# Attention and gated FFN on eight cores: inverse softmax sums spread by TensorE transposes, six named PSUM banks, and new instruction orders

## The chip, the cores and the metric

The kernel runs on all 8 cores of one Trainium2 chip. Each core computes 256 of the 2048 tokens (a quarter of one batch entry) and computes the keys and values of its whole batch entry itself, so no data passes between cores. The metric is the device time of the slowest core in microseconds. Times of this document are of that kind, or, where a trace is read, microseconds from the start of the span of one profiled execution.

## The reference

```python
xn = layernorm(x)                                   # x: 2 x 1024 x 512
q, k, v = split(xn @ w_qkv.T)                       # 16 query heads, 4 key/value heads, D = 128
q, k = layernorm(q)*qn_g + qn_b, layernorm(k)*kn_g + kn_b
q, k = rope(q), rope(k)                             # each k, v head serves 4 query heads
w = softmax(causal(q @ k.T / sqrt(D)))
s = (w @ v) @ w_o.T
f = (silu(xn @ Wg.T) * (xn @ Wu.T)) @ Wd.T          # W = (int32 - 128) * scale per row, hidden 1408
out = x + s * silu(f)
```

## The kernel before

Every float32 product is made of three passes over pairs of rounded numbers, a high and a low part (`PASSES`): high by high, high by low, low by high. So each operand is written twice: ScalarE (ACT) casts the high part, and VectorE (DVE) or GpSimd (POOL) subtracts it from the source for the low part.

The work of each engine is a list of named steps in `PE_ORDER`, `ACT_ORDER`, `DVE_ORDER`, `POOL_ORDER` and `SP_ORDER`. Each engine takes its list strictly in order, and each step waits on semaphores for its inputs and for the buffers it writes. SP's queue issues every DMA. The steps, by stage:

- Keys and values. For each of 8 token blocks n: `x` loads it; `xstat`, `xrstd` and `xnorm` normalise it; `xturn` transposes it on TensorE (PE); `xhi` and `xlo` make the two parts; `K` and `V` are 12 matmuls each (L854). The weights come by `kvw0` to `kvw7` (the first four for keys), `kvhi`, and `kwlo` on DVE or `vwlo` on POOL. Keys then go through `stat`, `rstd`, `nbias`, `norm`, `cross`, `rot`, `turn`, `hi`, `lo`.
- Scan. All FFN weight tiles are also loaded through a ring of three buffers (`scan0` to `scan16`), and ACT squares and sums them. `judge`, `count` and `wide` turn this into one number: whether the integer weights need a low part. PE and DVE load it into a register and branch on it. With these inputs it is zero, so the arm without low parts of the FFN weights runs.
- FFN. For each of 11 hidden chunks: `gu` (16 matmuls, L887), `silu`, `mul`, `hhi`, `hlo`, `down` (4 matmuls, L900). The first queries are made here too: `Q0.0` and `Q0.1`, 12 matmuls each (L865).
- Attention, for key head k = 0 to 3 and two query tiles: scores `S` (L914), `least` (masked copy and row minimum, DVE L788), `exp` with the row sum (ACT), transposes `T` (L926), `thi` and `tlo`, then `PV` (L941). `a` (L803) multiplies the accumulated PV by the inverse row sums; `ahi` and `alo` split it, and `O` (L954, L958) multiplies by w_o. `w37` to `w64` are the weights of Q and O, cast by `whi` and split by `wlo`.

The inverse sums lie on partitions, one per query, but `a` needs them along the free axis on all partitions. So POOL takes the power -1 (`linv`, L557), SP writes four columns to DRAM (`row`, L476), and SP reads them back to all partitions with a broadcast (`spread`, L483). Both wait in SP's list among the weight loads.

PSUM has six working banks: up to the first scores they are handed round in turn, after that three belong to Q, S and `turn`, two to T and one to the PV accumulator, so the first PV of a tile waits for `a` of the tile before.

In PE's list only the FFN steps stand in the two arms of the branch, the arm with low parts first. The arm without them is reached by a jump over it. All attention steps stand once, behind the join.

## Time and profile before

| | us |
|---|---|
| median of 3 runs | 250.36 |
| lowest and highest | 248.63, 256.85 |
| span of the profiled execution, slowest core (7) | 244.1 |
| spans of the eight cores | 235.9 to 244.1 |

The span goes from the first to the last instruction that the profile shows; the device time has some microseconds around it (the median is 6.3 us above the span, the lowest 4.5 us). A wait in square brackets, or behind the bar, is idle time of that engine, with the instruction that ended it. Matmuls are pipelined and their ends are modelled, so the busy time of PE overstates single instructions that overlap.

### The profile page before, as it was taken

What the parts mean: (1) busy time and instruction counts of PE and PEld (TensorE: products, weight loads), DVE (VectorE), ACT (ScalarE), POOL (GpSimd) and SP (SyncE); (2) the same over time, 40 slices, a digit from 0 to 9 for tenths busy, and PEclk for the clock granted to TensorE, in tenths of its full rate; (3) what the DMA queues carried; (4) which work ended last, traced back from release to release, by engine and by line L of the source; (5) the groups of instructions that cost most, each with busy time, mean ns of one, the idle gap of its engine ahead of it and who ended that gap; (6) DMA issues with size and microseconds to landing.
All of it is one profiled execution on the core that took longest, in us unless ns stands there. A gap on an engine that the chain in (4) does not pass through costs nothing.

```text
span 244.1 us, 3906 instructions; the slowest of 8 cores (235.9 to 244.1 us)
## 1 busy us (share of the span) xinstructions
PE 214.7 (88%) x1158; PEld 180.3 (74%) x1158; DVE 177.4 (73%) x476; ACT 168.6 (69%) x358; POOL 156.6 (64%) x173
## 2 busy tenths in 40 slices
PE   7466999998949959999998899998869999699993
PEld 7344888887839948997887787786658887588882
DVE  2718899999855984547976984888574878995543
ACT  2535998998868927896997744885751788676430
POOL 4336539968496872499847947768693688934230
PEclk9995999999999998999999999999997999999999
DMA  6999999889159660924307500618002531011202
GB/s 151 261 167 336 332 249 307 261 295 257 59 133 355 181 244 7 331 71 145 139 3 208 136 4 0 177 40 195 22 0 55 163 122 53 0 46 45 86 3 86
DMA packets 20760, 34.93 MB, mean 143 GB/s; under 512 B 3584, under 2 KB 4352, under 8 KB 20736
## 3 DMA queue, kind: packets, MB, share of 16 engines
q1 hardware_dynamic: 20736, 34.64, 48.1%
q8 instruction: 12, 0.20, 0.3%
q14 instruction: 12, 0.10, 0.2%
HBM read 34.09 MB, written 0.54 MB: 142 GB/s over the span
## 4 chain that ended last, share of the span: by engine, by line
PE 41%; DVE 18%; DMA 14%; issue 9%; POOL 7%; ACT 5%; SPq 4%; DVEq 0%; ACTq 0%; POOLq 0%
PE work L854 10%; DMA w_raw<-in_wo 7%; PE y_ps L954 6%; PE work L914 6%; PE work L941 6%; DMA xin<-in_x 4%; DVE rot L741 3%; PE work L865 3%; PE y_ps L958 3%; PE work L926 2%; DMA lrow<-l_rows 2%; POOL twist L540 2%; PE work L872 2%; DVE stats L725 2%; ACT pT L652 2%
## 5 line engine op out<-in xcount | busy, mean ns | idle before, releaser
L548 POOL TENSOR_TENSOR w_low<-w_raw,w_high 128x512 fp32r<-128x512 f32 x32 | 42.1, 1337 | 12.8 <-ACT w_high L617 12.8
L854 PE MATMUL work<-kv_high,xT 128*128 128x512 f32 x128 | 36.3, 416 | 4.6 <-DVE xq L714 4.5
L797 DVE TENSOR_TENSOR pT<-work,pT 128x512 fp32r<-128x512 f32 (+3 forms) x48 | 25.4, 553 | 15.3 <-ACT pT L652 15.0
L941 PE MATMUL work<-pT,values 128*128 128x512 f32 (+3 forms) x144 | 31.3, 356 | 4.0 <-DVE lrow L803 3.2
L652 ACT CAST pT<-work 128x512 fp32r<-128x512 f32 (+3 forms) x48 | 21.9, 481 | 15.7 <-PE work L926 15.0
L854 PEld LDWEIGHTS work<-kv_high,xT 128*128 128x128 f32 x128 | 24.2, 197 | 10.3 <-DVE xq L714 5.5
L914 PE MATMUL work<-keys,q 128*128 128x512 f32 (+3 forms) x144 | 29.8, 350 | 0.1
L941 PEld LDWEIGHTS work<-pT,values 128*128 128x128 f32 x144 | 23.4, 189 | 8.3 <-DVE lrow L803 3.9
L645 ACT ACTIVATE pbuf<-pbuf,least 128x128 f32<-128x128 f32 (+7 forms) x32 | 24.8, 780 | 6.7 <-DVE least L792 4.1
L788 DVE CUSTOM_DVE_ANT_0 pbuf<-work,hide 128x512 f32<-128x512 f32 (+3 forms) x48 | 25.0, 551 | 5.4 <-PE work L914 5.2
L594 ACT ACTIVATE rot<-work,nbias,rstd 128x128 f32<-128x128 f32 x64 | 25.1, 471 | 3.2 <-DVE nbias L735 3.1
L914 PEld LDWEIGHTS work<-keys,q 128*128 128x128 f32 x144 | 22.5, 188 | 3.0 <-DVE least L788 1.1
L617 ACT CAST w_high<-w_raw 128x512 fp32r<-128x512 f32 x32 | 19.4, 625 | 3.8 <-DMA w_raw<-in_wo 2.7
L562 POOL TENSOR_TENSOR aT<-lrow,aT 128x512 fp32r<-128x512 f32 x8 | 12.4, 1554 | 14.9 <-ACT aT L658 14.9
L926 PE MATMUL work<-ident,pbuf 128*128 128x128 f32 x144 | 21.1, 274 | 0.1
L865 PE MATMUL work<-w_high,xq 128*128 128x512 f32 x64 | 18.7, 415 | 2.7 <-DVE keys L748 2.7
L581 ACT ACTIVATE scan<-scan,minus_center 128x1024 f32<-128x1024 int32 (+1 forms) x17 | 19.4, 1152 | 2.0 <-DMA scan<-in_wu 1.5
L744 DVE TENSOR_TENSOR rot<-rot,twist 128x512 f32<-128x512 f32 x16 | 18.0, 1125 | 3.0 <-POOL twist L544 2.5
L926 PEld LDWEIGHTS work<-ident,pbuf 128*128 128x128 f32 x144 | 16.9, 140 | 3.5 <-DVE pT L797 0.9
L725 DVE BATCH_NORM_STATS2 stats<-work 128x6 f32<-128x128 f32 x64 | 14.2, 282 | 6.8 <-PE work L865 6.0
L540 POOL TENSOR_TENSOR twist<-rot,k_tables 128x256 f32<-128x256 f32 x16 | 13.9, 890 | 6.4 <-DVE k_tables L696 6.3
L854 PE MATMUL work<-kv_low,xT 128*128 128x512 f32 x64 | 17.8, 402 | 0.0
(104 smaller groups left out, 470.5 us busy)
## 6 DMA issues: line engine op xcount, KB each, us to landing
w_raw<-in_wq SPq DMA_DIRECT2D x16, 256.0 KB, 4.8
w_raw<-in_wo SPq DMA_DIRECT2D x16, 256.0 KB, 4.5
scan<-in_wg SPq DMA_DIRECT2D x11, 256.0 KB, 5.2
scan<-in_wu SPq DMA_DIRECT2D x11, 256.0 KB, 5.1
scan<-in_wd SPq DMA_DIRECT2D x11, 256.0 KB, 4.9
xin<-in_x SPq DMA_DIRECT2D x8, 256.0 KB, 5.9
kv_raw<-in_wkv SPq DMA_DIRECT2D x8, 256.0 KB, 6.9
lrow<-l_rows SPq DMA_DIRECT2D x8, 256.0 KB, 3.9
```

The lines of the kernel that those rows point to most:

```text
L548: pool.tensor_tensor(w_place(i, "low"), w_place(i, "raw"), w_place(i, "high"), ALU.subtract).then_inc(w_low_done, 1)
L581: act.activation(here.bitcast(F32), here, ACT.Square, bias=minus_center[:, :], scale=1.0, accum_out=squares[:, n:n + 1]).then_inc(scanned, 1)
L594: last = act.activation(rot[:, r % ROT_RING, h * D:(h + 1) * D], src[:, h * D:(h + 1) * D], ACT.Identity, bias=nbias[:, r % 2, h:h + 1], s ...
L645: act.activation(here, here, ACT.Exp, bias=least[:, n, 0:1], scale=-1.0, accum_out=lsum[:, n:n + 1]).then_inc(exp_done, 1)
L652: act.copy(pT[:, n % PT_RING, 0, 0:width], t_ps[:, n % T_RING, 0:width]).then_inc(p_high_done, 1)
L788: dve.tensor_tensor_reduce(weights(k, u, start // P, width // P), bank(("S", a))[:, 0:width], mask, 1.0, HIDDEN, ALU.add, ALU.min, accum_o ...
L797: dve.tensor_tensor(pT[:, n % PT_RING, 1, 0:width], t_ps[:, n % T_RING, 0:width], pT[:, n % PT_RING, 0, 0:width], ALU.subtract).then_inc(p ...
L854: last = pe.matmul(here, xT[:, n % XT_RING, xp, c, :], (kv_high, kv_low)[wp][:, of, c, :], start=c == 0 and xp == wp == 0, stop=c == KC - ...
L865: last = pe.matmul(here, xq[:, xp, c, tile * P:(tile + 1) * P], w_part(i, wp), start=c == 0 and xp == wp == 0, stop=c == KC - 1 and xp == 1)
L914: last = pe.matmul(here[:, 0:width], q[:, (k * TILES + tile) % Q_RING, qp, unit].rearrange("p h n -> p (h n)"), keys[:, k, kp, first:first ...
L926: last = pe.transpose(t_ps[:, n % T_RING, at * P:(at + 1) * P], weights(k, u, j, 1), ident[:, :])
L941: last = pe.matmul(a_ps[:, QUAD * P - width:], values[:, j, vp, k * D:(k + 1) * D], pT[:, n % PT_RING, pp, 0:width], start=j == 0 and vp = ...
```

## The change

1. Spread of the inverse sums. `row` and `spread` and the DRAM tensor are gone. `linv` is a DVE reciprocal of 128x4. A new PE step `lw` transposes each of the four columns, broadcast to 128x128, into a PSUM bank (4 transposes per tile, 8 tiles), and a new ACT step `lc` copies the bank to `attended` (128x512). `a`, `ahi` and `alo` work on that buffer; `ahi` and `alo` now read and write plain rows, where they read with a stride of four elements.
2. PSUM. Each step that takes a bank names it in PE's list (`K0@2`), and waits for the step that held that bank before; T, PV and `lw` share the six banks with the rest.
3. Constants. The four norm vectors, broadcast by four DMAs from 512 B rows, come as one load of 128x512, issued behind `rope`. The mask, `s_gate`, `s_up` and `s_down` come as one load (`consts0`) behind the last scan. The rope tables hold cosine and sine instead of cosine and both signs of sine (512 KB and 128 KB instead of 768 and 192).
4. Branch. In PE and DVE both arms hold all later steps up to the end, and the arm without low parts stands first. The program jumps over the other arm at its very end.
5. `least` for the second piece takes the minimum of the first as its start, so 16 `tensor_tensor` of 128x1 on DVE (L792) are gone.
6. All five lists have new orders. `g0` and `g1` (silu of the FFN's output on ACT) move from ahead of the first `exp` to the third head and to the end; `turn3` and `turn4` move behind the branch.

```diff
-                    dve.wait_ge(l_in[kq % L_RING], 16 * (kq // L_RING + 1))
-                    dve.tensor_tensor(attended(kq), a_ps.rearrange("p (u n) -> p u n", u=QUAD), attended(kq), ALU.mult).then_inc(a_done, 1)
+                    dve.wait_ge(spread_copied, kq + 1)
+                    here = by_unit(attended[:, kq % A_RING])
+                    dve.tensor_tensor(here, bank(("PV", (k, tile, 0))).rearrange("p (u h n) -> p u h n", u=QUAD, h=REP), here, ALU.mult).then_inc(a_done, 1)
+                if kind == "linv":
+                    dve.wait_ge(exp_done, (kq + 1) * QUAD)
+                    dve.reciprocal(linv[:, at], lsum[:, at]).then_inc(linv_done, 1)
...
+                if kind == "lw":
+                    pe.wait_ge(linv_done, kq + 1)
+                    for u in range(QUAD):
+                        column = linv[:, kq * QUAD + u:kq * QUAD + u + 1]
+                        last = pe.transpose(here[:, u * P:(u + 1) * P], column.to_broadcast([P, P]), ident[:, :])
+                    last.then_inc(spread, 1)
...
+                if kind == "lc":
+                    if kq >= A_RING:
+                        act.wait_ge(a_low_done, kq - A_RING + 1)
+                    act.wait_ge(spread, kq + 1)
+                    act.copy(by_unit(attended[:, kq % A_RING]), bank(("lw", a)).rearrange("p (u h n) -> p u h n", u=QUAD, h=REP)).then_inc(spread_copied, 1)
...
-                    for i, name in enumerate(("qg", "qb", "kg", "kb")):
-                        sp.dma_start(rows[:, i, :], t[name].rearrange("(o d) -> o d", o=1).to_broadcast([P, D])).then_inc(rows_in, 16)
+                    sp.dma_start(rows[:, :, :], t["norms"]).then_inc(rows_in, 16)
...
-            with pe.If_ne(has_low, 0):
-                for step in ffn:
+            with pe.If_eq(has_low, 0):
+                for step in after:
+                    tensor_step(*step, low_weights=False)
+            with pe.Else():
+                for step in after:
                     tensor_step(*step)
```

The head of two of the lists, before and after:

```diff
-xturn0 xturn1 xturn2 K0 K1 V0 xturn3 V1 xturn4 V2 K2 V3 V4 xturn5 turn0 K3
+xturn0@0 xturn1@1 K0@2 xturn2@3 K1@4 V0@5 V1@0 xturn3@1 K2@3 V2@5 K3@0 xturn4@1
...
-x0 x1 x2 kvw0 kvw1 kvw2 kvw3 kvw4 kvw5 norms0 x3 kvw6 kvw7 scan0 scan1
+x0 x1 x2 kvw0 kvw1 kvw2 kvw3 kvw4 kvw5 kvw6 x3 x4 kvw7 scan0 x5 scan1 rope0 norms0
```

DVE near the start of the program, before. `BN_STATS x_stats` is `xstat3`, the statistics of the fourth token block; the pair `xT`, `xq` ahead of it is `xlo0`, and the two pairs behind it are `xlo1` and `xlo2`.

```order
L756 TENSOR_TENSOR kv_low<-kv_raw,kv_high 128x512
L707 TENSOR_SCALAR xin<-xin,x_moments,x_rstd 128x512 x2
L756 TENSOR_TENSOR kv_low<-kv_raw,kv_high 128x512 x3
L713 TENSOR_TENSOR xT<-work,xT 128x512
L714 TENSOR_TENSOR xq<-work,xq 128x4x32
L700 BN_STATS x_stats<-xin 128x6
L702 COPY touched<-x_stats 128x1
L703 BN_AGGR x_moments<-x_stats 128x2
L713 TENSOR_TENSOR xT<-work,xT 128x512
L714 TENSOR_TENSOR xq<-work,xq 128x4x32
```

The same place after. `BN_STATS stats` in the last row is `stat0`, on the first keys.

```order
L699 TENSOR_SCALAR xin<-xin,x_moments,x_rstd 128x512 x2
L748 TENSOR_TENSOR kv_low<-kv_raw,kv_high 128x512 x2
L705 TENSOR_TENSOR xT<-work,xT 128x512
L706 TENSOR_TENSOR xq<-work,xq 128x4x32
L748 TENSOR_TENSOR kv_low<-kv_raw,kv_high 128x512 x2
L699 TENSOR_SCALAR xin<-xin,x_moments,x_rstd 128x512
L705 TENSOR_TENSOR xT<-work,xT 128x512
L706 TENSOR_TENSOR xq<-work,xq 128x4x32
L705 TENSOR_TENSOR xT<-work,xT 128x512
L706 TENSOR_TENSOR xq<-work,xq 128x4x32
L717 BN_STATS stats<-work 128x6 x4
```

`xlo1` and `xlo2` stood behind `xstat3` and now stand ahead of it; `stat0` does too.

PE at its branch, before: the last V, the load of the number, the branch. The row behind the branch belongs to the arm with low parts, over which the program jumps.

```order
L854 MATMUL work<-kv_high,xT 128x512 x4
L854 MATMUL work<-kv_low,xT 128x512 x4
L854 MATMUL work<-kv_high,xT 128x512 x4
L970 TENSOR_LOAD wide
L971 COMPARE_AND_BRANCH
L887 MATMUL work<-xq,w_high 128x256 x2
```

The same place after. `any_wide` is `count0`, and `ident,rot` is `turn2`.

```order
L854 MATMUL work<-kv_high,xT 128x512 x4
L876 MATMUL work<-any_wide,ones 128x1
L872 MATMUL work<-ident,rot 128x128 x4
L969 TENSOR_LOAD wide
L970 COMPARE_AND_BRANCH
L887 MATMUL work<-xq,w_high 128x256 x48
```

`count0` moved from ahead of the last V to behind it, and the row behind the branch is now the one that runs.

PE between the scores of the first key head and its first PV, before. `ident,pbuf` rows are T, `xq` rows are Q1.0 and Q1.1.

```order
L926 MATMUL work<-ident,pbuf 128x128 x7
L865 MATMUL work<-w_high,xq 128x512 x4
L865 MATMUL work<-w_low,xq 128x512 x4
L865 MATMUL work<-w_high,xq 128x512 x4
L926 MATMUL work<-ident,pbuf 128x128 x3
L865 MATMUL work<-w_high,xq 128x512 x4
L865 MATMUL work<-w_low,xq 128x512 x4
L865 MATMUL work<-w_high,xq 128x512 x4
L926 MATMUL work<-ident,pbuf 128x128 x8
```

The same place after. `ident,linv` is `lw0`.

```order
L921 MATMUL work<-ident,pbuf 128x128 x7
L865 MATMUL work<-w_high,xq 128x512 x4
L865 MATMUL work<-w_low,xq 128x512 x4
L865 MATMUL work<-w_high,xq 128x512 x4
L921 MATMUL work<-ident,pbuf 128x128 x2
L865 MATMUL work<-w_high,xq 128x512 x4
L865 MATMUL work<-w_low,xq 128x512 x4
L865 MATMUL work<-w_high,xq 128x512 x4
L941 MATMUL work<-ident,linv 128x128 x4
L921 MATMUL work<-ident,pbuf 128x128
L933 MATMUL work<-pT,values 128x512 x3
L921 MATMUL work<-ident,pbuf 128x128 x4
```

The four transposes of `lw0` stand ahead of the fourth T and the first PV, and the first PV stands ahead of the second tile's transposes.

## Rows read from the trace of the kernel before

**Rows 1.** span and mean granted clock of two of the eight cores.

```profile
core 0: 237.5 us, clock 0.983
core 7: 244.1 us, clock 0.972
```

**Rows 2.** the page of core 7, busy time of each engine.

```profile
PE 214.7 (88%) x1158; PEld 180.3 (74%) x1158; DVE 177.4 (73%) x476; ACT 168.6 (69%) x358; POOL 156.6 (64%) x173
```

**Rows 3.** core 7 by stage: us, PE busy, PEclk, DMA share, GB/s.

```profile
20.60:68.30 47.70, 46.98 (x214) 0.95 0.82 254
71.65:115.85 44.20, 41.20 (x265) 0.96 0.60 192
115.85:240.10 124.25, 115.24 (x625) 0.99 0.26 75
```

**Rows 4.** waits of PE, core 7: releaser, us in total, times, longest.

```profile
PE work L854 <- DVE xq L714: 4.5, 1, 4.5
PE work L887 <- issue: 3.4, 1, 3.4
PE work L941 <- DVE lrow L803: 3.2, 3, 1.7
PE work L865 <- DVE keys L748: 2.7, 1, 2.7
PE work L872 <- DVE rot L744: 2.6, 2, 2.0
PE work L872 <- DVE least L788: 2.3, 1, 2.3
```

**Rows 5.** core 7 in 2 us stretches; last columns PEclk, DMA share, GB/s.

```profile
12.00:14.00 2.00, 1.88 (x9) 1.25 (x8) 1.00 (x3) 1.83 (x5) 2.00 (x2) 1.00 0.91 54
22.00:24.00 2.00, 2.00 (x6) 1.55 (x5) 1.97 (x14) 1.69 (x3) 1.71 (x3) 0.50 1.11 390
```

**Rows 6.** DVE of core 7 in order of time: start us, us, instruction [idle before].

```profile
12.71 0.28 DVE L714 TENSOR_TENSOR xq<-work,xq 128x128 fp32r<-128x128 f32 x1
18.82 0.69 DVE L700 BATCH_NORM_STATS2 x_stats<-xin 128x6 f32<-128x512 f32 x1 [5.82 <-DMA xin<-in_x]
```

**Rows 7.** PE of core 7 in order of time.

```profile
10.86 1.17 PE L854 MATMUL work<-kv_high,xT 128*128 128x512 f32 x4
20.62 3.78 PE L854 MATMUL work<-kv_high,xT 128*128 128x512 f32 x8 [4.53 <-DVE xq L714]
27.03 1.18 PE L854 MATMUL work<-kv_high,xT 128*128 128x512 f32 x4
32.17 1.98 PE L854 MATMUL work<-kv_high,xT 128*128 128x512 f32 x8
71.65 5.98 PE L887 MATMUL work<-xq,w_high 128*128 128x256 f32 x48 [3.37 <-issue]
```

**Rows 8.** PE of core 0 in order of time.

```profile
20.86 1.18 PE L854 MATMUL work<-kv_high,xT 128*128 128x512 f32 x4
67.37 7.49 PE L887 MATMUL work<-xq,w_high 128*128 128x256 f32 x48 [2.38 <-issue]
```

**Rows 9.** DVE of core 7 behind its own branch.

```profile
68.07 0.69 DVE L748 TENSOR_TENSOR keys<-work,keys 128x512 fp32r<-128x512 f32 x1 [1.19 <-issue]
```

**Rows 10.** groups of instructions on core 7 by form: busy us, mean ns, idle before.

```profile
L803 DVE TENSOR_TENSOR lrow<-work,lrow 128x512 f32<-128x512 f32 x8 | 8.7, 1082 | 1.7 <-DMA lrow<-l_rows 1.1 <-PE work L941 0.6
L557 POOL TENSOR_TENSOR linv<-lsum,minus_one 128x4 f32<-128x4 f32 x8 | 8.5, 1066 | 6.8 <-ACT pbuf L645 6.8
L652 ACT CAST pT<-work 128x512 fp32r<-128x512 f32 x24 | 13.6, 590 | 5.8 <-PE work L926 5.2 <-PE work L941 0.3
L645 ACT ACT_TABLE_LOAD x1 | 1.3, 1283 | 0.0
```

**Rows 11.** eight transposes in a row on PE of core 7.

```profile
228.06 1.03 PE L926 MATMUL work<-ident,pbuf 128*128 128x128 f32 x8
```

**Rows 12.** DMA issues of core 7: count, KB each, us to landing.

```profile
out_x<-gate SPq DMA_DIRECT2D x2, 256.0 KB, 2.0
```

More of the change, by code:

```diff
@@ new lines @@
+PE_ORDER, BANK = order_in_banks("""
+xturn0@0 xturn1@1 K0@2 xturn2@3 K1@4 V0@5 V1@0 xturn3@1 K2@3 V2@5 K3@0 xturn4@1 xturn5@2 V3@4 V4@5 V5@1 turn0@2 K4@3
+xturn6@4 xturn7@5 K5@2 V6@4 turn1@5 K6@1 K7@0 V7@4 count0@3 turn2@5 branch0 gu0@3 gu1@2 gu2@3 down0 gu3@2 gu4@3 down1
+down2 turn3@4 turn4@2 Q0.0@3 Q0.1@1 down3 gu5@0 gu6@5 gu7@4 turn5@0 down4 gu8@5 turn6@2 turn7@3 down5 down6 gu9@4
+gu10@5 turn8@0 down7 down8 S0.0.0@2 S0.1.0@1 S0.2.0@3 S0.3.0@4 turn9@0 down9 down10 S0.4.0@5 S0.4.1@0 S0.5.0@2
@@ L140 @@
-""")
+xstat0 xstat1 xstat2 xnorm0 xnorm1 kwlo0 kwlo1 xlo0 kwlo2 kwlo3 xnorm2 xlo1 xlo2 stat0 xstat3 xstat4 xstat5 xnorm3
+stat1 xnorm4 vlo0 nbias0 vlo1 xlo3 nbias1 tables0 tables1 xnorm5 tables2 stat2 vlo2 xlo4 xlo5 scale0 nbias2 rot0
+xstat6 xstat7 stat3 vlo3 vlo4 xnorm6 xnorm7 lo0 stat4 xlo6 xlo7 nbias3 vlo5 rot1 rot2 nbias4 stat5 tables3 vlo6 stat6
+tables4 lo1 nbias5 judge0 wide0 rot3 rot4 fork0 mul0 stat7 mul1 mul2 tables5 rot5 vlo7 mul3 mul4 nbias6 nbias7 stat8
+stat9 lo2 lo3 nbias8 nbias9 mul5 mul6 rot6 lo4 rot7 mul7 mul8 rot8 lo5 lo6 lo7 mul9 lo8 mul10 rot9 lo9 least0.0.0
@@ L145 @@
[L145 to L148 removed]
+xrstd0 xrstd1 xrstd2 vwlo0 vwlo1 vwlo2 vwlo3 xrstd3 xrstd4 rstd0 rstd1 xrstd5 cross0 rstd2 cross1 xrstd6 xrstd7 cross2
@@ L171, in last_use, with until @@
-def last_use(bank, uses):
-    return max((n for n, step in enumerate(uses) if WORK_BANK[step] == bank), default=None)
-WORK_BEFORE = {step: last_use(WORK_BANK[step], WORK_USES[:n]) for n, step in enumerate(WORK_USES)}
-LENT = {bank: last_use(bank, WORK_USES) for bank in range(WORK_RING, WIDE_RING)}
+w41 w42 w43 w44 xown0 w45 w46 w47 w48 w49 w50 w51 w52 w53 w54 w55 w56 w57 w58 w59 w60 w61 w62 w63 w64 store0 store1
+""")
+def until(steps, kind):
+    at = [step[0] for step in steps].index(kind)
+    return steps[:at], steps[at + 1:]
@@ L179, in pieces @@
+IN_BANKS = [step for step in PE_ORDER if step in BANK]
+HELD_BEFORE = {step: next((other for other in reversed(IN_BANKS[:n]) if BANK[other] == BANK[step]), None) for n, step in enumerate(IN_BANKS)}
 def pieces(u):
@@ L343, in bank @@
         def bank(step):
-            return work[:, WORK_BANK[step], :]
+            return work[:, BANK[step], :]
         def by_head(ap):
@@ L811, in vector_step @@
                     dve.tensor_tensor(gate[:, i, :], gate[:, i, :], x_own[:, i, :], ALU.add).then_inc(result_done, 1)
-            before, ffn, after = split_order(DVE_ORDER, ("flo",))
+            before, after = until(DVE_ORDER, "fork")
             for step in before:
@@ L818, in _ @@
             dve.reg_load(has_low, wide[0:1, 0:1])
-            with dve.If_ne(has_low, 0):
-                for step in ffn:
+            with dve.If_eq(has_low, 0):
+                for step in after:
                     vector_step(*step)
             with dve.Else():
-                for step in ffn:
-                    if step[0] != "flo":
-                        vector_step(*step)
+                lows = 0
+                for step in after:
+                    while lows < LOWS_BEFORE.get(step, 0):
+                        vector_step("flo", (FFN_PLACES[lows],))
+                        lows += 1
+                    vector_step(*step)
             dve.end_ifs()
-            for step in after:
-                vector_step(*step)
         @block.tensor
@@ L931, in tensor_step @@
                     width = len(t_units(tile, j)) * P
-                    if n == 0:
-                        pe.wait_ge(v_low_done, BLOCKS)
-                        wait_work(pe, LENT[WIDE_RING - 1])
-                    if j == 0 and k + tile > 0:
-                        pe.wait_ge(a_done, k * TILES + tile)
+                    pe.wait_ge(v_low_done, BLOCKS)
+                    out_t = bank((kind, (k, tile, 0)))
                     pe.wait_ge(p_high_done, n + 1)
@@ L964, in _ @@
                 pe.matmul(y_ps[:, 0, 0:P], ident[:, :], ident[:, :], start=True, stop=True)
-            before, ffn, after = split_order(PE_ORDER, ("gu", "down"))
+            before, after = until(PE_ORDER, "branch")
             for step in before:
```

313 lines of the change are left out of this document (142 added, 171 removed).

## The prediction

> **What bounds the kernel now.** I read the cores first. The slowest is core 7 with 244.1 us, while core 0 needs 237.5 us at nearly the same clock [rows 1]. The median of the runs shown, 250.36 us, is 6.3 us above the profiled span. I make the sum against the span of 244.1 us and put the same 6.3 us on top.
>
> The page of core 7 has TensorE (PE) busy for 88% of the span, VectorE (DVE) for 73%, ScalarE (ACT) for 69% and GpSimd (POOL) for 64% [rows 2]. By stage, PE is busy 46.98 of 47.70 us in the second part of keys and values, 41.20 of 44.20 us in the FFN, and 115.24 of 124.25 us in attention [rows 3]. So the end is set by PE's own list, and a change can win only what PE stands idle, what it does at half clock, and what it does in instructions that go away. The third of these is negative here, since instructions are added.
>
> PE's waits on core 7 are few and have names [rows 4]: 4.5 us in keys and values for `xlo1` (DVE L714), 3.4 us at the branch, 2.7 us ahead of Q0, and in attention 3.2 us for `a` (DVE L803), 2.6 us for `rot` and 2.3 us for `least`. That is 18.7 us together.
>
> The first wait has a cost behind it. DVE ended `xlo0` at 12.99 us and stood idle for 5.82 us, because `xstat3` waited for the load of x3; `xlo1` stood behind it [rows 6]. PE stood for 4.53 us until 20.62 us, and the 8 matmuls that followed took 3.78 us, where the granted clock was 0.50, so 1.2 GHz [rows 5, 7]. And x3 was late because the DMA engines were busy without moving much: 54 GB/s at a DMA share of 0.91 between 12 and 14 us, beside 390 GB/s from 22 to 24 us [rows 5]. Just ahead of x3, SP had issued the four broadcast loads of the norm vectors. On core 0 the first matmul of V1 came at 20.86 us; on core 7 at 27.03 us [rows 7, 8]. The first FFN matmul came at 67.37 us on core 0 and at 71.65 us on core 7. So of a lead of 6.17 us at V1, 4.28 us was left at the branch. The rest was lost to other waits in between, since ACT with the scans and DVE are nearly full there too.
>
> **The change part by part.**
>
> Start of keys and values. `xlo1` and `xlo2` no longer stand behind `xstat3`, and the norm loads no longer stand ahead of x3. K0 can start about when it did, at 10.9 us [rows 7]. K0, K1, V0 and V1 are 48 matmuls. At full clock 8 take 1.98 us [rows 7], so 48 take 11.9 us, and V1 ends at about 22.9 us. That leaves no time for the low parts of the value weights on POOL to be late, against which stands the overlap that the modelled ends count twice. Before, V1 ended on core 7 at about 30.0 us (27.03 plus 12 matmuls). The lead at V1 is 7.1 us. I let survive what survived between core 0 and core 7: 4.28/6.17, which is 0.69. That makes **-4.9 us**. The bounds are 0 (all given back to the scans) and -7.1.
>
> Less work ahead of the branch. `turn3` and `turn4` move behind it. Eight transposes take 1.03 us [rows 11], so this is -1.0 us ahead of the branch and +1.0 us behind it, together zero. On ACT two casts of queries' and keys' kind and two weight casts, about 0.6 us each (the form of 590 ns) [rows 10], move behind the last scan, which is 2.4 us; DVE loses two `rot` pairs and one `stat` ahead of `wide`. ACT and DVE are what held core 0 back, so I take a bit more than half of 2.4: **-1.5 us**. The bounds are 0 and -2.4.
>
> Branch. PE stood for 3.37 us on core 7 and 2.38 us on core 0 [rows 7, 8]; DVE, which jumps over a much shorter arm, stood for 1.19 us [rows 9]. In the new program PE falls through to the arm that runs. It pays the load of the number, and because `count0` now comes behind the last V, also the way from PE to DVE and back, of which `turn2` (half of 1.03 us) covers a part. I take 1.2 + 0.7 = 1.9 us: **-1.5 us**. The bounds are +1 (the answer comes late and the jump costs the same) and -2.2 (as on DVE). The Trainium skill's page Runtime: NRT & Kernel Launch, section Instruction fetch mechanics, says that a taken branch to a page outside the prefetched window forces a fetch before execution goes on. The difference between PE and DVE in these rows agrees.
>
> End of the program. DVE and PE now jump over the other arm at the end. The jump costs up to 3.4 us on the engine, and beside it lies the store of the result with 2.0 us [rows 12]. So it costs between 0 and 1.4 us: **+0.5 us**.
>
> FFN. The 2.7 us ahead of Q0 came from a bank whose holder (`lo` of the keys) was late. Banks are now named, but Q0 also comes earlier in the list. I take half: -1.3 us, bounds 0 and -2.7. Against it stands that the weight loads have about 9 us less of a lead in front of the same DMA queue, where they were issued with the end of V: +0.7. Together **-0.6 us**.
>
> Attention. The added transposes of `lw` are 8 x 4 = 32. By the row of eight transposes in 1.03 us they cost 32 x 0.129 = 4.1 us on PE, all on the path [rows 11]. No row shows a transpose of a broadcast column; the nearest are these, and I take their price. Below, 0.09 us each would make 2.9 us; above, the doubled price 8.2 us. The wait for `a`, 3.2 us, goes away, since the PV accumulators have a bank of their own kind: -3.2 us. Of the waits for `rot` and `least`, 4.9 us, I take half: -2.4 us. Sum: **-1.5 us**, bounds +4 and -5. ACT gets 8 copies `lc` (0.59 us each, 4.7 us) and two more table loads of 1.28 us; `ahi` no longer reads with a stride. POOL loses 8 `linv` of 1.07 us, and DVE the 16 small minima. ACT's 4.7 + 2.6 us are spread over 124 us in which it is not the fullest engine; if the table loads by `g0` were to lie on the path they would cost 2.6 us. `g1` at the end lies beside the last PV steps.
>
> The sum: -4.9 - 1.5 - 1.5 + 0.5 - 0.6 - 1.5 = -9.5 us. The span would be 234.6 us, and the time 250.4 - 9.5 = 240.9 us. That is 3.8% less.
>
> **The rivals.**
>
> A. The start is not faster in the DMA engines. The Trainium skill's page DMA: Bandwidth & Descriptors, Specifications, puts the smallest transfer at line rate at 512 B, and by it the broadcast rows of 512 B would have been harmless. The row of 54 GB/s at a share of 0.91 speaks against that [rows 5]; for it speaks that the scans' first loads were in the queue as well. As a mechanism of this kernel: x3 and the last value weights land as late as before, near 19 us, so V0 begins at 20.6 us as before. Only K1's last matmuls and the half clock are won, about 2 us instead of 7.1 at V1, so -1.4 instead of -4.9. The time would be 244.4 us. Or the lead is there and the scans' ring gives all of it back: 245.8 us. Chance 0.17.
>
> B. More is won. All of 7.1 us survives and PE's waits in attention go entirely: -2.2 - 2.5 more, 236 us. Chance 0.13.
>
> C. The new chain stands in PE's list. `lw` waits for `linv` on DVE, which stands behind `tlo` and `least` steps. Behind `lw` wait T and PV in PE's list, and `lc` sits in ACT's list ahead of `thi` steps on which PV waits. Before, the 3.2 us show that the slow way through DRAM was nearly hidden, so there is more to lose than to win. The gain without it is 9.5 us over 8 tiles: at 1.2 us of standing per tile it is gone, and at 1.8 us per tile the kernel is slower by 2%. At 2 us per tile, the time is 257 us; POOL's and SP's share of the wait no longer exists, which speaks against it. Chance 0.09.
>
> D. It doesn't do what it says: the waits only change names, and the end is where it was, at 250 us. PE is 88% busy and each wait removed may meet the next one. Chance 0.10.
>
> E. The forecast: 237.5 to 244. Chance 0.51.
>
> **How the numbers follow.** The predicted time is 240.5 us, the sum rounded down a little because only its start, and not the rest, has its bound near. About 2% of the time is what a measurement of this kernel can tell from no change, so the limits are 245.4 and 255.4 us. Faster by over 2%: E and B, 0.64, and a bit more than half of A, 0.10, together 0.74. Slower by over 2%: most of C and a little of D, 0.09. The same: 0.17. The range of 233 to 249 us leaves out C, half of D and the far end of B, about 2 in 10.
>
> **What would show it.** In the profile of the changed kernel, step by step: no wait of several microseconds on `xlo1`, a DMA rate of about 300 GB/s from 12 to 16 us, and V1 at its end by 23 us; the first FFN matmul between 62 and 66 us on all cores, and a smaller spread between them; an idle time of 1 to 2.5 us behind the branch; the first scores near 107 us; 32 transposes at about 0.13 us each; and a sum of PE's waits in attention below 5 us. The prediction is wrong if the first FFN matmul comes after 68 us, if `lw` or the first T behind it shows waits of more than 1 us in most tiles, or if ACT's `thi` is found late behind `lc` or a table load.

## The result and the profile after

| | before | changed |
|---|---|---|
| median, us | 253.61 | 230.49 |
| lowest and highest | 248.63, 259.93 | 229.32, 232.85 |
| slowest core of the profiled execution | 244.1 (core 7) | 227.9 (core 2) |

The times are those of four runs each. In some executions the cores of a die show a lower granted clock and the time is longer; the ratio, 0.921 with a 95% interval from 0.906 to 0.936, compares the runs without this, here called undisturbed, whose medians are 249.5 and 229.7 us. So the changed kernel is faster. The direction was forecast. The size was not: the forecast was 240.5 us, and 230.49 us lies 2.5 us below the range. Runs of the kernel before scatter over 11 to 17 us in every series and those of the changed kernel over 3.5 us.

The cores of the changed kernel, which answer to [rows 1], all lie within 3.2 us (two of eight shown):

```profile
core 2: 227.9 us, clock 0.991
core 4: 224.7 us, clock 0.998
```

From the page: the busy line of core 2, which answers to [rows 2], and the granted clock in 40 slices.

```profile
PE 212.3 (93%) x1190; PEld 181.1 (79%) x1190; DVE 165.2 (72%) x464; ACT 171.5 (75%) x369; POOL 141.2 (62%) x164
...
PEclk9799999999999999999999999999999999999999
```

And the same row of the page of before, core 7:

```profile
PEclk9995999999999998999999999999997999999999
```

TensorE works for 2.4 us less than before, although 32 transposes were added, and its span is 16.2 us shorter. So most of the gain is time in which it stood. The dips of the clock behind the start (the 5, the 8 and the 7 of before) are gone: each had come behind a wait of 2 to 4.5 us.

TensorE's waits on core 2, which answer to [rows 4] (in total, times, longest, in us):

```profile
PE work L840 <- DVE xin L699: 4.5, 2, 2.8
PE y_ps L963 <- POOL ident L489: 1.5, 1, 1.5
PE work L872 <- DVE values L744: 0.9, 1, 0.9
PE work L876 <- DVE any_wide L654: 0.7, 1, 0.7
PE work L887 <- ACT w_high L594: 0.5, 1, 0.5
PE work L865 <- POOL w_low L533: 0.5, 1, 0.5
PE work L933 <- DVE pT L789: 0.5, 1, 0.5
PE work L933 <- ACT pT L633: 0.5, 1, 0.5
PE work L921 <- ACT rot L574: 0.4, 1, 0.4
```

The first two rows are the start of the program, up to 11 us, where the kernel before also stood (core 7: 3.2 and 1.5 us for the same steps). Of the others none reaches 1 us. The waits for `xlo1`, for `lo` ahead of Q0, for `a`, and that of 3.4 us at the branch are not there.

Stretches of core 2, as in [rows 3]: the FFN, then the first scores to the end of the last matmul (columns: stretch, us, busy us and instructions of PE, PEld, DVE, ACT and POOL, granted clock, DMA share, GB/s).

```profile
63.51:103.66 40.15, 38.45 (x260) 34.70 (x261) 24.00 (x62) 37.65 (x81) 30.85 (x37) 1.00 0.73 212
103.66:224.00 120.34, 117.65 (x669) 99.89 (x667) 87.90 (x248) 88.42 (x196) 73.14 (x69) 1.00 0.21 64
```

Single rows of TensorE on core 2: the end of V1 and the start of the next step, the `count` and the first FFN matmul, the first scores and what now stands behind them, and `lw0` with its successor.

```profile
22.27 1.07 PE L854 MATMUL work<-kv_high,xT 128*128 128x512 f32 x4
23.18 0.60 PE L840 MATMUL work<-ident,xin 128*128 128x128 f32 x4
...
62.12 0.35 PE L876 MATMUL work<-any_wide,ones 128*128 128x1 f32 x2 [0.70 <-DVE any_wide L654]
...
63.51 2.75 PE L887 MATMUL work<-xq,w_high 128*128 128x256 f32 x21 [0.54 <-ACT w_high L594]
...
103.66 2.07 PE L913 MATMUL work<-keys,q 128*128 128x128 f32 x12
105.57 0.60 PE L872 MATMUL work<-ident,rot 128*128 128x128 f32 x4
105.92 2.11 PE L900 MATMUL y_ps<-w_high,hT 128*128 128x512 f32 x8
107.87 3.31 PE L913 MATMUL work<-keys,q 128*128 128x384 f32 x18
...
118.93 0.60 PE L941 MATMUL work<-ident,linv 128*128 128x128 f32 x4
119.37 0.27 PE L921 MATMUL work<-ident,pbuf 128*128 128x128 f32 x1
```

One trap is in these rows. The first scores mark the end of the FFN stage, but 12 score matmuls now stand ahead of the last `turn` and `down` steps. So 2.30 us of FFN work (105.57 to 107.87, on core 2) lie behind the mark, and the stages are to be corrected by that. The first starts of the FFN matmuls and of the scores on each core, as means over the eight cores of the two profiled executions:

| us, mean of 8 cores | before | changed | difference | corrected |
|---|---|---|---|---|
| start to the first FFN matmul | 70.1 | 62.7 | -7.4 | -7.4 |
| to the first scores | 44.4 | 39.9 | -4.5 | -2.2 |
| to the end of the span | 126.0 | 123.7 | -2.3 | -4.6 |
| span | 240.5 | 226.3 | -14.2 | -14.2 |

### The profile page after: what moved, and what is told of

Its sections match the earlier page's. It is cut to its first block, busy times and chain, and to the rows that moved or that the text cites. A ratio compares the mean times of both kernels' runs of the same rounds, so it can differ in the third digit from the quotient of the medians.

```text
span 227.9 us, 3994 instructions; the slowest of 8 cores (224.7 to 227.9 us)
## 1 busy us (share of the span) xinstructions
PE 212.3 (93%) x1190; PEld 181.1 (79%) x1190; DVE 165.2 (72%) x464; ACT 171.5 (75%) x369; POOL 141.2 (62%) x164
## 4 chain that ended last, share of the span: by engine, by line
PE 63%; DMA 13%; DVE 10%; POOL 3%; ACT 3%; issue 3%; SPq 3%; DVEq 0%; ACTq 0%; POOLq 0%
PE work L913 11%; PE work L854 10%; PE work L933 8%; PE work L865 7%; PE y_ps L953 7%; DMA xin<-in_x 6%; PE work L887 5%; PE work L921 4%; DMA w_raw<-in_wq 4%; DMA scan<-in_wu 4%; PE y_ps L957 3%; PE y_ps L900 3%; PE work L872 3%; POOL w_low L533 2%; DVE nbias L727 2%
## 5 line engine op out<-in xcount | busy, mean ns | idle before, releaser
L533 POOL TENSOR_TENSOR w_low<-w_raw,w_high 128x512 fp32r<-128x512 f32 x32 | 41.1, 1306 | 20.5 <-ACT w_high L597 20.5
L854 PE MATMUL work<-kv_high,xT 128*128 128x512 f32 x128 | 34.2, 401 | 0.0
L789 DVE TENSOR_TENSOR pT<-work,pT 128x512 fp32r<-128x512 f32 (+3 forms) x48 | 24.2, 547 | 7.5 <-ACT pT L633 7.4
L913 PE MATMUL work<-keys,q 128*128 128x512 f32 (+3 forms) x144 | 28.1, 345 | 0.0
L633 ACT CAST pT<-work 128x512 fp32r<-128x512 f32 (+3 forms) x48 | 20.8, 492 | 2.2 <-PE work L921 1.8
L782 DVE CUSTOM_DVE_ANT_0 pbuf<-work,hide 128x512 f32<-128x512 f32 (+3 forms) x32 | 17.4, 570 | 3.1 <-PE work L913 3.0
L525 POOL TENSOR_TENSOR twist<-rot,k_tables 128x256 f32<-128x256 f32 x16 | 12.7, 815 | 10.7 <-DVE k_tables L688 7.2
L865 PE MATMUL work<-w_high,xq 128*128 128x512 f32 x64 | 17.6, 400 | 0.0
L513 POOL TENSOR_TENSOR rstd<-veps,minus_half 128x4 f32<-128x4 f32 x16 | 16.5, 1029 | 1.3
L541 POOL TENSOR_TENSOR aT<-attended,aT 128x512 fp32r<-128x512 f32 x8 | 10.8, 1354 | 9.8 <-ACT aT L645 9.8
## 6 DMA issues: line engine op xcount, KB each, us to landing
w_raw<-in_wq SPq DMA_DIRECT2D x16, 256.0 KB, 3.8
w_raw<-in_wo SPq DMA_DIRECT2D x16, 256.0 KB, 3.4
scan<-in_wg SPq DMA_DIRECT2D x11, 256.0 KB, 4.2
scan<-in_wu SPq DMA_DIRECT2D x11, 256.0 KB, 4.5
scan<-in_wd SPq DMA_DIRECT2D x11, 256.0 KB, 5.0
xin<-in_x SPq DMA_DIRECT2D x8, 256.0 KB, 4.6
kv_raw<-in_wkv SPq DMA_DIRECT2D x8, 256.0 KB, 7.2
w_raw<-in_wg SPq DMA_DIRECT2D x6, 256.0 KB, 6.6
```

Of the source, the lines that this page charges most:

```text
L533: pool.tensor_tensor(w_place(i, "low"), w_place(i, "raw"), w_place(i, "high"), ALU.subtract).then_inc(w_low_done, 1)
L633: act.copy(pT[:, n % PT_RING, 0, 0:width], bank(("T", a))[:, 0:width]).then_inc(p_high_done, 1)
L789: dve.tensor_tensor(pT[:, n % PT_RING, 1, 0:width], bank(("T", a))[:, 0:width], pT[:, n % PT_RING, 0, 0:width], ALU.subtract).then_inc(p_l ...
L854: last = pe.matmul(here, xT[:, n % XT_RING, xp, c, :], (kv_high, kv_low)[wp][:, of, c, :], start=c == 0 and xp == wp == 0, stop=c == KC - ...
L865: last = pe.matmul(here, xq[:, xp, c, tile * P:(tile + 1) * P], w_part(i, wp), start=c == 0 and xp == wp == 0, stop=c == KC - 1 and xp == 1)
L913: last = pe.matmul(here[:, 0:width], q[:, (k * TILES + tile) % Q_RING, qp, unit].rearrange("p h n -> p (h n)"), keys[:, k, kp, first:first ...
```

## The experiments

Twelve kernels, each with 4 to 10 runs, in three series. The table has the median of all runs and that of the undisturbed ones (one to nine), and the same three stages, uncorrected, as means over the cores of each profiled execution. The kernel before ran in each series; its medians were 251.5, 252.8 and 255.6 us, undisturbed 247.4 (one run), 251.4 and 245.8 us (one run).

The changed kernel itself did not run in these series. In the six kernels derived from it whose edit leaves the start alone, V1 ended 0.6 to 1.5 us later than in the changed kernel's own trace, in the mean of the cores. So differences of 1 or 2 us against it show nothing, and a part is better priced by the stage in which its edit acts than by the median.

| kernel | median, us | undisturbed | lowest, highest | to FFN | FFN | to the end |
|---|---|---|---|---|---|---|
| before | 253.6 | 249.5 | 248.6, 259.9 | 70.1 | 44.4 | 126.0 |
| b_norms | 253.3 | 251.4 | 250.2, 254.5 | 68.9 | 44.0 | 133.9 |
| b_xlo | 249.5 | 247.3 | 245.8, 256.0 | 70.7 | 44.4 | 124.9 |
| b_both | 253.4 | 252.8 | 251.3, 254.4 | 69.6 | 44.4 | 132.4 |
| b_arms | 252.8 | 247.5 | 247.5, 254.5 | 67.3 | 45.9 | 128.0 |
| b_lo5 | 251.4 | 249.3 | 248.5, 254.8 | 70.9 | 42.6 | 130.6 |
| changed | 230.5 | 229.7 | 229.3, 232.9 | 62.7 | 39.9 | 123.7 |
| a_norms | 237.7 | 237.6 | 237.2, 239.3 | 67.9 | 40.1 | 123.9 |
| a_swap | 239.0 | 239.0 | 237.5, 239.6 | 70.6 | 40.2 | 123.4 |
| a_g | 234.2 | 234.2 | 232.1, 235.1 | 63.5 | 40.5 | 126.2 |
| a_pv | 247.0 | 246.8 | 246.3, 247.4 | 63.9 | 40.1 | 138.4 |
| a_banks | 248.0 | 247.8 | 246.9, 256.4 | 64.2 | 40.2 | 139.6 |
| a_dram | 260.1 | 260.0 | 259.7, 265.0 | 64.4 | 40.2 | 150.3 |
| a_dram2 | 265.7 | 265.7 | 264.9, 268.7 | 63.9 | 39.9 | 156.7 |

**The start, in the kernel before.** b_norms loads the norm vectors as one plain block behind `rope`; b_xlo moves two steps; b_both does both.

```diff
-xlo0 xstat3 xlo1 xlo2
+xlo0 xlo1 xlo2 xstat3
...
-x0 x1 x2 kvw0 kvw1 kvw2 kvw3 kvw4 kvw5 norms0 x3 kvw6 kvw7 scan0 scan1 x4 x5 rope0 scan2
+x0 x1 x2 kvw0 kvw1 kvw2 kvw3 kvw4 kvw5 x3 kvw6 kvw7 scan0 scan1 x4 x5 rope0 norms0 scan2
```

> The kernel before, with the four norm vectors as one plain load behind the rope tables instead of four broadcast loads ahead of x3. Theory (the broadcast of 512 B rows starves the DMA engines): the rate between 12 and 14 us, 54 GB/s on core 7, rises above 250 GB/s, x3 is there near 13 us instead of 18.8 us, the wait of PE for xlo1 (4.5 us) is gone or under 1 us though the order is the old one, and the time falls by about 5 us, to near 0.98. Rival (the queue is full with scan loads anyway): x3 still lands after 17 us and the time stays within 1%.

> The kernel before, with xlo1 and xlo2 ahead of xstat3 in VectorE's list, and nothing else. Theory that the loads are the cause: V0 still waits for the last value weights near 19 us, so PE wins only the last matmuls of K1 and the time falls by 0 to 2 us. Rival that the order is the cause: the first FFN matmul comes 4 us or more earlier on core 7, and the time falls by 4 us or more.

> The kernel before with both: the plain norm load behind the rope tables, and xlo1 and xlo2 ahead of xstat3. By my sum this holds the 4.9 us of the start: ratio near 0.98, first FFN matmul near 67 us on all cores and the spread of the spans of the cores (8 us before) under 3 us. If the two parts share one cause, it is no faster than the better one of them.

The DMA engines did get faster. Core 2 of b_norms, where core 7 of before had 54 GB/s [rows 5]:

```profile
12.00:14.00 2.00, 2.00 (x7) 1.57 (x6) 2.00 (x4) 1.95 (x6) 1.61 (x2) 0.53 1.03 334
```

The first FFN matmul came within 67.3 to 70.1 us on all cores (before 66.6 to 73.9), and still nothing was won: attention took 7.9 us longer in the mean. So the rate behaved as expected, and the time did not. TensorE's waits behind 105 us on core 2 of b_norms say where:

```profile
PE work L940 <- DVE lrow L802: 6.1, 4, 4.4
PE work L940 <- ACT pT L651: 3.5, 1, 3.5
```

`lrow` is the buffer into which the inverse sums come back from DRAM. The DMA issues show it (median us from issue to landing), in b_norms:

```profile
lrow<-l_rows SPq DMA_DIRECT2D x8, 256.0 KB, 6.1
```

and in the kernel before:

```profile
lrow<-l_rows SPq DMA_DIRECT2D x8, 256.0 KB, 3.9
```

By core this landing took 3.7 to 4.7 us in the kernel before, 3.6 to 4.8 in b_xlo, where attention took 125 us, and 4.9 to 6.6 in b_norms. The 48 cores of the six traces with the old order agree: attention took 124.2 to 129.8 us on the 27 cores with a landing of up to 4.8 us, and 127.9 to 138.2 us on the 21 others. So a long landing and a long attention go together, and an earlier start was lost there. That is read from traces: no experiment changed the landing alone. Why the transfers take longer when the starts of the eight cores lie closer together was not tested.

**The norm loads, in the changed kernel.** a_norms puts the four broadcast loads back.

```diff
-                    sp.dma_start(rows[:, :, :], t["norms"]).then_inc(rows_in, 16)
+                    for i, name in enumerate(("qg", "qb", "kg", "kb")):
+                        sp.dma_start(rows[:, i, :], t[name].rearrange("(o d) -> o d", o=1).to_broadcast([P, D])).then_inc(rows_in, 16)
...
-kvw5 kvw6 x3 x4
+kvw5 norms0 kvw6 x3 x4
```

> The changed kernel with the four broadcast norm loads back at their old place ahead of the last key and value weights. Theory: the low DMA rate around 12 us returns, V0 waits, and the time rises by 3 to 6 us against the changed kernel, with a wide scatter between cores and runs. Rival (the new order hides it): within 1 us of the changed kernel's 230.5 us.

The median rose by 7.2 us (undisturbed by 7.9), more than the 3 to 6 us expected. In the mean of the cores 5.2 of 5.6 us lie ahead of the FFN; on the slowest core the span grew by 8.0 us. On core 3 of a_norms the DMA engines were busy and moved little:

```profile
12.00:14.00 2.00, 2.00 (x6) 1.61 (x6) 2.00 (x5) 1.40 (x4) 1.04 (x1) 0.50 0.85 21
14.00:16.00 2.00, 2.00 (x11) 1.64 (x11) 0.05 (x1) 0.00 (x0) 1.63 (x2) 0.93 0.88 49
16.00:18.00 2.00, 2.00 (x10) 1.62 (x10) 0.00 (x0) 0.00 (x0) 0.00 (x0) 1.00 0.92 59
```

In the changed kernel, core 2:

```profile
12.00:14.00 2.00, 2.00 (x9) 1.60 (x9) 2.00 (x4) 2.00 (x6) 0.67 (x1) 0.91 0.84 128
14.00:16.00 2.00, 2.00 (x13) 1.65 (x12) 0.47 (x3) 1.05 (x3) 2.00 (x3) 1.00 0.96 333
```

All eight cores of a_norms moved only 16 to 53 GB/s between 12 and 14 us, but with DMA shares from 0.05 to 0.85: on core 0 the engines were nearly idle. On four cores the rate was back above 150 GB/s from 14 us on. So the low rate is common to all cores; that it keeps the engines busy is not. The edit changes two things at once, the form of the loads and their place; one plain load at the early place was not tried.

The same loads cost 7 to 8 us here and nothing there: in the changed kernel, attention takes 123.9 and 123.7 us with and without them, so what is lost at the start reaches the end whole.

**The branch.** a_swap exchanges the arms of the changed kernel, so that the far jump comes ahead of the FFN and none at the end. b_arms gives the kernel before the fall-through arms.

```diff
-            with pe.If_eq(has_low, 0):
-                for step in after:
-                    tensor_step(*step, low_weights=False)
-            with pe.Else():
+            with pe.If_ne(has_low, 0):
                 for step in after:
                     tensor_step(*step)
+            with pe.Else():
+                for step in after:
+                    tensor_step(*step, low_weights=False)
```

> The changed kernel with the arms of both branches exchanged: the arm with low parts stands first, so the program jumps over it (a far jump, ahead of the FFN) and not at the end. Theory (the 3.4 us idle of PE in the kernel before is the jump, not the load of the number): the idle time of PE behind the branch rises from 0.5 us to 2 to 3.5 us and the time by 1.5 to 3 us. Rival (it was the load and the order of count and V): no more than 0.5 us.

> The kernel before, with one edit: the arm without low parts stands first, both arms hold all later steps, and the jump over the other arm comes at the very end. Orders, banks, loads and the spread are those of before. Theory (the branch's stall is the jump over the arm that does not run, and PE and DVE get it back only where the end does not pay it): the idle time of PE behind the branch falls from 2.4 to 3.4 us to under 1.2 us, and the first FFN matmul comes 2 to 3 us earlier on each core. Rival 1 (the lead is kept to the end): median 2 to 3 us below the kernel before of this call. Rival 2 (the lead is eaten by the waits ahead of Q0 and in attention, whose lists are filled as they were, as it went with the norm loads): within 1 us of the kernel before. I hold rival 2 the likelier, 0.6.

TensorE behind the branch, core 7 of a_swap:

```profile
72.63 7.40 PE L887 MATMUL work<-xq,w_high 128*128 128x256 f32 x48 [6.49 <-issue]
```

and core 7 of b_arms, where the first FFN matmul has no idle time ahead of it:

```profile
66.04 5.92 PE L885 MATMUL work<-xq,w_high 128*128 128x256 f32 x48
```

A jump over the FFN steps alone cost 2.4 to 3.9 us on the eight cores of the kernel before; over all later steps it costs 5.8 to 8.4 us, and falling through left 0.5 to 0.6 us in the changed kernel. In the mean that is 6.1 us for the jump; 1.5 us of the 7.9 us by which the FFN of a_swap began later were there at the end of V1 already. The expected rise was 1.5 to 3 us, from the price of the shorter jump. The Trainium skill's page Runtime: NRT & Kernel Launch, section Instruction fetch mechanics, says that a taken branch to a page outside the prefetched window has to fetch that page first; these rows agree with it. At the end the same jump is nearly free: from the first scores to the end, a_swap needs 123.4 us and the changed kernel, which has the jump there, 123.7. b_arms won 2.8 us at the FFN and gave it back behind (+1.5 and +2.0 us), with the wait ahead of Q0 grown from 2.0 to 2.7 us to 3.2 to 3.4 us. In the median it cannot be told from the kernel before, as its second rival said.

**The wait ahead of Q0.** b_lo5 moves one step in the list of DVE.

```diff
-mul2 flo13 flo14 rot6 flo15 rot7 tables4 mul3 lo5 mul4
+mul2 flo13 flo14 rot6 lo5 flo15 rot7 tables4 mul3 mul4
```

> The kernel before, with one edit: lo5 moves in the list of VectorE from behind mul3 to behind rot6, that is later, so that the mul steps it stood ahead of come sooner. It measures whether the wait of 2.7 us ahead of Q0, and the half clock behind it, hang on lo as the holder of the bank. Theory A (the wait hangs on lo5): it gets longer, Q0 stands 4 us or more, and the first scores come 1 to 3 us later; median 1 to 3 us above the kernel before. Theory B (the wait is a matter of mul and silu ahead): it shrinks under 1 us, the half clock behind it goes, first scores 2 to 4 us earlier, median 0 to 3 us below.

The text on record has the direction wrong: `rot6` stands ahead of `mul3`, so `lo5` comes earlier. With the direction put right, theory A asks for a wait that goes, and it went: no core shows a wait ahead of Q0 in the trace, and a stage of 42.6 instead of 44.4 us. So the wait hung on `lo5`, the holder of the bank, and it with the half clock behind it was worth 1.8 us. And again it was lost in attention, whose waits on core 7 of b_lo5 are:

```profile
PE work L941 <- DVE lrow L803: 4.8, 3, 4.0
PE work L941 <- ACT pT L652: 3.5, 1, 3.5
```

**The spread.** a_dram undoes part 1 in the changed kernel: the power on POOL, `row` and `spread` among the weight loads as before, no `lw` and `lc`. a_dram2 keeps the reciprocal on DVE and its places.

```diff
-w41 w42 w43 w44 xown0 w45 w46 w47
+w41 w42 w43 row0 xown0 spread0 w44 w45 row1 w46 spread1 w47
...
-                    dve.wait_ge(spread_copied, kq + 1)
+                    dve.wait_ge(l_in[kq % A_RING], 16 * (kq // A_RING + 1))
```

> The changed kernel with part 1 undone: inverse sums by GpSimd's power, out to DRAM and back by a broadcast load among SP's weight loads, the strided buffer of before, no lw and no lc. Theory (the spread was the smaller part and costs PE 4.1 us while it removes 3.2 us of waits): within 2 us of the changed kernel. Rival (the spread's latency set where the PV steps could stand, so it is worth most of what attention won): slower by 4 us or more, with waits of PE for a (DVE) above 4 us, and SP's weight loads late behind the row steps.

> The changed kernel with the spread of the inverse sums through DRAM (row and spread in SP's list as before), but with linv as the reciprocal on VectorE at its places in the new list instead of the power on GpSimd. If what cost 30 us was that linv stood in GpSimd's list behind the low parts of weights (SP waited 48.5 us for linv in the run with the power): 240 to 248 us. If it is the way through DRAM itself and its places in SP's list (row lands after 5.9 us, spread after 6.2 us, and the weight loads stand behind both): 254 us or more, and the waits of the matmuls for w_high stay.

They came out 29.6 and 35.2 us above the changed kernel, and slower than the kernel before; the theory of a difference under 2 us is out. By stage, 26.6 and 33.0 us lie in attention. The largest waits of TensorE on core 6 of a_dram, and the largest of SP's queue:

```profile
PE work L961 <- ACT pT L662: 10.4, 2, 6.9
PE work L893 <- ACT w_high L626: 6.1, 1, 6.1
PE work L961 <- DVE pT L818: 4.9, 2, 4.6
...
SPq L484 <- POOL linv L566: 48.5, 4, 21.9
```

and the stretch behind 104 us of that core:

```profile
104.00:256.00 152.00, 123.70 (x637) 102.87 (x635) 87.20 (x240) 87.94 (x188) 81.99 (x77) 0.92 0.34 67
```

TensorE stood for 28.3 of 152.0 us there and ran at a clock of 0.92; in the changed kernel it stood for 2.7 of 120.3 us at 1.00. POOL's list was not the cause, since a_dram2 is no better and SP waits there longer still (core 5):

```profile
SPq L485 <- DVE linv L826: 62.9, 6, 23.3
```

So it is the way through DRAM with its places in SP's list, in lists laid out for a kernel without it. While SP waits for a row, the weight loads behind it stand. The trace of core 6 tells how much hangs on which: TensorE's four longest waits were 4.59, 3.48, 6.15 and 6.94 us, and in the same order these are the waits behind them, the first for the sums, the other three for weights.

```profile
127.44 1.05 DVE L825 TENSOR_TENSOR lrow<-work,lrow 128x512 f32<-128x512 f32 x1 [5.01 <-DMA lrow<-l_rows]
167.44 0.62 ACT L626 CAST w_high<-w_raw 128x512 fp32r<-128x512 f32 x1 [6.13 <-DMA w_raw<-in_wo]
192.28 0.62 ACT L626 CAST w_high<-w_raw 128x512 fp32r<-128x512 f32 x1 [7.28 <-DMA w_raw<-in_wq]
240.00 0.62 ACT L626 CAST w_high<-w_raw 128x512 fp32r<-128x512 f32 x1 [9.71 <-DMA w_raw<-in_wo]
```

SP issued weight loads at 161.10, 185.99 and 233.26 us, each right behind a `row` or `spread` that it had waited for; in the changed kernel ACT waited 0.7 us in all for these weights. So on this core 16.6 of 21.2 us go back to the blocked queue, and 4.6 us to the late sums. No run tried the two apart.

**The PSUM banks.** a_banks adds three waits to the changed kernel: the first PV of a tile waits for `a` of the tile before, and each T for the `tlo` three pieces back (`a4` moves ahead, so that nothing locks). a_pv has only the first.

```diff
+                    if j == 0 and k + tile > 0:
+                        pe.wait_ge(a_done, k * TILES + tile)
...
+                    if n >= 3:
+                        pe.wait_ge(p_low_done, n - 2)
```

> The changed kernel with added waits that take away the freedom of the named banks in attention: the first PV of a tile waits for a of the tile before (as with one accumulator), a T waits for the tlo of three T before it, and a4 stands earlier in VectorE's list so that the waits can be met. Nothing is left out. Theory (the banks are worth about what the waits of PE in attention were, 8 us): slower by 3 to 8 us. Rival (order and spread do it, the banks are only a name): within 1 us.

> The changed kernel, with an added wait: the first PV of a tile waits for a of the tile before, as with the one accumulator bank of before; a4 moves ahead in the list of VectorE so that this can't lock. The other waits of the run with three of them are not in it. If the PV bank carries what the named banks win in attention: 243 to 248 us, nearly the 247.97 us of that run. If the T and S banks carry as much: near 239 us. If neither counts for itself: within 2 us of the 230.5 us of the changed kernel.

a_pv is 16.5 us above the changed kernel, a_banks 17.5 (8 at most were expected of it); 14.7 and 15.9 us of that lie in attention. So the T banks carry about 1 us, which is within the scatter, and the bank of PV the rest. The new place of `a4`, which both have, was not tried without the wait. Core 6 of a_pv, the wait in total and its longest case, and the clock around that:

```profile
PE work L935 <- DVE attended L797: 9.1, 3, 4.6
```

```profile
163.54 2.90 PE L935 MATMUL work<-pT,values 128*128 128x512 f32 x6 [4.61 <-DVE attended L797]
```

```profile
159.00:163.50 4.50, 0.00 (x0) 0.00 (x0) 4.25 (x7) 2.29 (x6) 3.99 (x5) 0.78 0.07 28
163.50:165.50 2.00, 1.96 (x5) 1.60 (x6) 0.00 (x0) 0.00 (x0) 2.00 (x2) 0.50 0.03 8
165.50:168.00 2.50, 2.50 (x12) 2.20 (x11) 0.00 (x0) 0.00 (x0) 0.36 (x1) 0.50 0.00 0
```

Six PV matmuls behind the wait took 2.90 us at a granted clock of 0.50, 1.2 GHz, as all did in the 4.5 us that followed it. At full clock they would have taken about half, so a wait of 4.6 us costs nearly 7 by this estimate.

**The silu of the FFN's output.** a_g puts `g0` and `g1` back ahead of the first `exp`, and `ys0` and `ys1` behind the first `least` steps (these had to move with them, ahead of the first transposes).

```diff
-whi39 whi40 exp0.0
+whi39 whi40 g0 g1 exp0.0
...
-least0.3.0 least0.4.0
+least0.3.0 ys0 ys1 least0.4.0
```

> The changed kernel with g0 and g1 back ahead of the first exp (and ys0, ys1 of VectorE behind the fourth least so that they can be). Two table loads of 1.28 us on ScalarE are gone, but g0, g1 and one table load then stand ahead of the first exp, where the scores wait. Theory (moving them off the first exp is worth something, the table loads lie under other work): slower by 0.5 to 2 us. Rival (the table loads in the third head are on the path): faster by 1 to 2 us.

It cost 3.7 us by the medians, more than the 2 us expected, and 2.5 us in attention; the rest lies ahead of it and is within the scatter. All eight cores have one new wait there, shown for core 2:

```profile
PE work L921 <- DVE least L782: 2.2, 1, 2.2
```

At the first `exp` nothing covers these steps; later they lie beside work.

## Why the prediction was right in direction and too small in size

The steps, against the sum of the prediction.

- **Start of keys and values, less work, branch: -7.9 forecast, -7.4 in the mean and -8.1 between the slowest cores.** The sum is right, and so are two signs that were named: V1 ended at 22.3 to 23.3 us, the first FFN matmul came at 62.0 to 63.5 us on all cores. The terms are less so: in the mean V1 ended 3.8 us earlier, not 7.1 as on core 7, and the idle time ahead of the first FFN matmul shrank by 2.5 us. The DMA rate came to 333 GB/s only from 14 us on; it was 128 in the 2 us before that. Rival A falls with a_norms: with the early broadcast loads the rate fell to 16 to 53 GB/s on all cores, and without them 5.2 us are won at the FFN. The Trainium skill's page DMA: Bandwidth & Descriptors, Specifications, puts line rate at 512 B and up; with these rows of 512 B in the queue core 3 moved 21 to 59 GB/s, and the measurement decides. Why the rate is low was not tried. That `xlo1` behind `xstat3` had a share is not borne out: b_xlo, on the kernel before, changed nothing. The factor of 0.69 for what a lead at V1 leaves at the branch fits neither kernel: from a_norms to the changed kernel 4.9 us at V1 became 5.2 us at the FFN, and from the kernel before to b_norms 2.4 us became 1.2. And that a lead at the branch reaches the end, which the sum took for granted, held in the changed kernel and not in the kernel before.
- **Branch: -1.5 forecast.** The two waits that are left are 0.70 and 0.54 us, 1.2 instead of my 1.9. The price of the far jump was undersized by more: 5.8 to 8.4 us in a_swap.
- **End of the program: +0.5 forecast.** a_swap shows +0.3.
- **FFN: -0.6 forecast, -2.2 measured (corrected).** The first scores came at 103.7 us on core 2, or 106.0 with the moved steps, where 107 was named. The mis-sized term is the wait ahead of Q0. I took half of 2.7 us; it went altogether, and with it the half clock of the matmuls behind it. b_lo5 gives 1.8 us for both. The +0.7 for less lead of the weights did not show.
- **Attention: -1.5 forecast, -4.6 measured (corrected).** `lw` costs less than I took: `lw0` holds TensorE from 118.93 to 119.37 us, and 8 times 0.4 is 3.2 us instead of 4.1. The waits for `rot` and `least`, of which I took half, went nearly whole. I had counted 2.6 us for `rot`; 0.6 of it lay ahead of attention. On core 7 of before the waits in attention were 3.2 us for `a`, 2.3 for `least`, 2.0 for `rot` and 0.8 for `pT`, together 8.3 us; on core 2 of the changed kernel those for `pT` and `rot` are 1.6 us. These 6.7 us less the 3.2 us make 3.5 on the core that waited most. In the mean of the cores all waits in attention fell from 6.5 to 1.4 us, which less 3.2 makes 1.9. Of the rest there is the half clock behind the wait for `rot`, an estimated 1.7 us on core 7 of before (2 us at 0.65 and 2 us at 0.50):

```profile
182.00:184.00 2.00, 2.00 (x9) 1.67 (x10) 0.28 (x1) 1.08 (x2) 2.00 (x3) 0.65 0.04 1
184.00:186.00 2.00, 2.00 (x6) 1.55 (x5) 1.01 (x2) 0.00 (x0) 1.11 (x1) 0.50 0.00 0
```

- **What lies around the span: 6.3 us on top.** This term was wrong, and it alone is worth 3.7 us. The changed kernel's median is 2.6 us above its span, and in its own profiled execution and the twelve of the experiments the time is 1.75 to 1.92 us above the span of the same execution. By that the span of 244.1 us belongs to an execution of about 246 us, faster than every time shown for it. The difference to the median was scatter of the kernel before, not a constant.

By the terms: forecast span 234.6 us, measured 227.9 us. The missing 6.7 us are 1.6 in the FFN, 3.6 in attention with the end of the program, less 0.5 at the start; the other 2.0 us come from the spread of the cores, since core 7 of before lay 3.6 us above the mean of its cores and core 2 of the changed kernel lies 1.6 us above its.

Of the rivals, B came nearest: nearly all waits in attention went, and its 236 us are a span of some 230 with the 6.3 us on top, against 227.9 measured. C was priced at 2 us of standing per tile; `lw` in fact waits for nothing. D is out. What no rival had is the way in which the parts hang together. The sum took each part as a number of its own, worked out from waits of before. Undone one at a time in the changed kernel, and priced in the mean of the cores by the stage in which it acts, the DRAM way is worth 26.6 us, the PV bank 14.7, the jump 6.1, the norm loads 5.2 and the place of `g0` and `g1` 2.5, which is 55.1 us for spans that are 14.2 us shorter. And the norm loads, the arms and `lo5`, each mended alone in the kernel before, gave nothing that a median can tell. The likely reason is that the new lists are laid for short ways and free banks: `a` may come late in DVE's list since PV does not wait for it. These prices hold for the new lists alone; how fast new lists made for the DRAM way or for one PV bank would be was not tried. What a wait of 3.2 us for `a` in the old list shows is how well the old list hid that dependence, not what it costs a new list.

Open stays what makes the runs of the kernel before scatter, and how the price of the DRAM way divides between latency and the blocked queue on all cores. The smaller rope tables, the single load of constants, the 16 small minima and the new orders by themselves were not tried apart.

## What to carry to other kernels

When several ties are cut at once, don't sum the waits that they show in the old order: ask what order they forbade, and price the new order as a whole; that a part alone brings nothing is no proof that it is worthless. Look at the granted clock behind a wait of TensorE before pricing it: behind waits of 4.53, 4.61 and 1.96 us the matmuls ran at or near half clock here, behind 2.67 to 3.37 us at the branch of four cores they did not. And compare a profiled span with the time of its own execution before a constant is put on top of it.
